# Reordering ScalarE's program in layers 0 and 2 of a graph kernel: copy and rectification of finished tiles, and the shifts

**Trace summary.** The page is one execution under the profiler, slowest core; times in us unless marked ns, Lnnn a source line. Parts: engine busy times, 40 slices in busy tenths (PEclk is TensorE's granted clock), DMA queues, the critical chain, the costliest instruction groups (busy, mean ns, idle before and its releaser), DMA issues.

```text
span 5563.8 us, 49219 instructions
## 1 busy us (share of the span) xinstructions
PE 3768.0 (68%) x14733; PEld 2718.8 (49%) x14734; DVE 2549.2 (46%) x6947; ACT 986.5 (18%) x2731; POOL 3525.1 (63%) x3842
## 2 busy tenths in 40 slices
PE   6867666666555555588976666666565666557999
PEld 6755444444344333356754444444444444445666
DVE  7888566655444444444443333333333222224434
ACT  6514333332000000023321100000100000005221
POOL 7857777776777777710017777777677777763232
PEclk9989888777877777799987878777778777778999
DMA  3435444443333333300013333333344333335221
GB/s 89 126 91 158 113 113 114 113 114 102 104 104 105 105 106 105 105 20 30 20 45 107 110 112 111 112 111 112 106 130 116 105 106 105 105 96 192 81 94 55
DMA packets 288448, 562.68 MB, mean 101 GB/s; under 512 B 87123, under 2 KB 174148, under 8 KB 288050
## 3 DMA queue, kind: packets, MB, share of 16 engines
q0 software_dynamic: 168496, 457.67, 29.0%
q1 hardware_dynamic: 112566, 95.01, 5.5%
q10 hardware_dynamic: 7118, 6.83, 0.5%
HBM read 500.53 MB, written 61.72 MB: 101 GB/s over the span
## 4 chain that ended last, share of the span: by engine, by line
POOL 43%; PE 18%; issue 14%; DMA 1%; DVE 1%; ACT 0%; SPq 0%; DVEq 0%; POOLq 0%; ACTq 0%
POOL WORK L684 42%; PE PSA L1140 4%; PE PSA L1126 4%; PE PSA L1036 3%; PE PSA L1052 3%; PE PSA L977 1%; DMA WORK<-tab,SRC 1%; PE PSA L853 1%; PE PSA L989 1%; PE PSA L1094 1%; POOL slots_x L755 1%; PE PSA L961 0%; PE PSA L1109 0%; PE PSA L1024 0%; DVE XIN L2027 0%
## 5 line engine op out<-in xcount | busy, mean ns | idle before, releaser
L684 POOL DMA_INDIRECT WORK<-tab,SRC x3240 | 3074.6, 949 | 1545.1 <-issue 958.8
L853 PE MATMUL PSA<-WORK,XIN 128*128 128x256 f32 x3928 | 1380.0, 514 | 960.2 <-DMA WORK<-tab,SRC 795.3
L1689 DVE TENSOR_TENSOR ACC<-ACC,PSA 64x256 f32 x1664 | 696.1, 418 | 2043.0 <-PE PSA L853 2024.6
L853 PEld LDWEIGHTS PSA<-WORK,XIN 128*128 128x128 f32 x3928 | 963.1, 256 | 1330.7 <-DMA WORK<-tab,SRC 928.2
L853 PE MATMUL PSA<-WORK,XT 128*128 128x256 f32 x2552 | 875.5, 503 | 583.4 <-DMA WORK<-tab,SRC 492.8
L853 PEld LDWEIGHTS PSA<-WORK,XT 128*128 128x128 f32 x2552 | 609.3, 249 | 822.8 <-DMA WORK<-tab,SRC 609.3
L1218 ACT ACTIVATE WORK<-PSA 128x256 f32<-128x256 f32 x98 | 37.0, 378 | 1309.1 <-PE PSA L961 1307.2
L1662 DVE TENSOR_TENSOR XIN<-PSA,DST 128x512 f32<-128x512 f32 x378 | 256.6, 680 | 2.4 <-issue 1.6
L1140 PE MATMUL PSA<-ACC,WORK 128*128 128x256 f32 (+1 forms) x1024 | 230.3, 379 | 0.0
L1126 PE MATMUL PSA<-WORK,ACC 128*128 128x489 f32 (+1 forms) x512 | 213.5, 578 | 0.4 <-ACT WORK L1448 0.4
L1140 PEld LDWEIGHTS PSA<-ACC,WORK 128*128 128x128 f32 (+1 forms) x1024 | 185.7, 185 | 31.4 <-issue 3.5
(11 more groups left out here) (312 smaller groups left out, 3775.7 us busy)
## 6 DMA issues: line engine op xcount, KB each, us to landing
WORK<-tab,SRC POOLq DMA_INDIRECT x3240
ACC<-in_L_ffn_w SPq DMA_DIRECT2D x16, 1024.0 KB
tab<-WORK SPq DMA_DIRECT2D x98, 128.0 KB, 1.8
slots_x<-FILL SPq DMA_DIRECT2D x4, 2080.0 KB, 23.2
ACC<-slots_x SPq DMA_DIRECT2D x8, 910.0 KB
tab<-ACC SPq DMA_DIRECT2D x49, 128.0 KB, 1.8
WORK<-tab SPq DMA_DIRECT2D x49, 128.0 KB, 2.2
before_y<-X SPq DMA_DIRECT2D x7, 896.0 KB, 4.2
```

The source lines that it names most:

```text
L684: po.indirect_dma_start(out=rows[:, 0:width], out_offset=None, in_=tab[:, :], in_offset=bass.IndirectOffsetOnAxis(ap=SRC[:, c:c + 1].bitca ...
L853: last = pe.matmul(PS[h][:, 0:D], chosen[:, j * P:(j + 1) * P], rows[:, 0:D], start=(j == 0), stop=(j == Q - 1))
L1689: return ve.tensor_tensor(rows, rows, PS[h][half, 0:D], ALU.add)
```

**Timings so far.**

| what | value |
|---|---|
| median of three runs (lowest to highest) | 5561.62 us (5561.55 to 5566.82) |
| the profiled execution: its time, its span | 5565.5 us, 5563.8 us |
| busy, share of the span: PE, DVE, ACT, POOL | 68%, 46%, 18%, 63% |
| chain that ended last: POOL, PE, issue | 43%, 18%, 14% |
| idle of GpSimd until VectorE freed slots, 440 to 1350 us | 7.3 us in 24 waits, longest 0.3 us |
| idle of GpSimd until the last store of layer 0's table | 20.4 us, once |
| idle of TensorE's product of a tile (L893) until ScalarE's copy, 440 to 1350 us | 91.1 us in 42 waits |
| idle of ScalarE's root (L1205) until VectorE, 440 to 1350 us | 473.2 us in 186 waits |

**Reference program.**

```python
def _gcn_layer(x, W, b, src, dst, norm, n_nodes):        # layers 0 and 1
    xt = x @ W
    msg = xt[src] * norm[:, None]
    agg = jax.ops.segment_sum(msg, dst, num_segments=n_nodes)
    return jax.nn.relu(agg + b)
...
deg_out = jax.ops.segment_sum(edge_weight, src, num_segments=N_NODES)
deg_in = jax.ops.segment_sum(edge_weight, dst, num_segments=N_NODES)
norm = edge_weight * jax.lax.rsqrt(deg_out[src] * deg_in[dst] + EPS)
h6 = _gcn_layer(h5_all, W6, b6, src, dst, norm, N_NODES)
h7 = _gcn_layer(h6, W7, b7, src, dst, norm, N_NODES)
...
def gcn_conv(h, W, b):                                    # layers 2 and 3
    m = (h @ W)[src] * norm[:, None]
    return jax.ops.segment_sum(m, dst, num_segments=n) + b
x1 = gcn_conv(x, W1, b1)
x1 = x1 / jnp.maximum(jnp.linalg.norm(x1, axis=-1, keepdims=True), 1e-12)
x2 = gcn_conv(x1, W2, b2)
```

**Change tried.** In layer 0, ScalarE's loop over the groups now has the copy of a tile two groups further up and the rectification three groups further up: at step g it copies the tile of group g+2 and rectifies that of group g+1, where it copied that of g and rectified that of g-2. The roots (g+3) and the scales (g+2) keep their places, so they stand behind another tile's copy or rectification in the program. In layer 2 the copy of a tile stands in front of the shift of a node tile in the same step. No instruction is added or removed.

```diff
@@ -1238,11 +1238,10 @@
                     roots(g + 3)
                 if g + 2 < NGR:
                     scale_selection(g + 2)
-                if g in EARLY:
-                    copy_early(0, EARLY[g])
-                if g - 2 in EARLY:
-                    rectify(EARLY[g - 2])
-            rectify(TAIL - 1)
+                if g + 2 in EARLY:
+                    copy_early(0, EARLY[g + 2])
+                if g + 1 in EARLY:
+                    rectify(EARLY[g + 1])
             for t in range(TAIL, NT):
                 copy_early(0, t)
             for t in range(TAIL, NT):
@@ -1350,10 +1349,10 @@
             for g in range(NGR):
+                if g in EARLY:
+                    copy_early(2, EARLY[g])
                 if g < NT:
                     shift_node(g)
-                if g in EARLY:
-                    copy_early(2, EARLY[g])
                 if g - 2 in EARLY:
                     length(EARLY[g - 2])
```

**Predicted.** The prediction took GpSimd's issue of gathers as the bound. It added 0 us for layer 2, 3 to 8 at group 46 and 2 at the layer's end, 5 to 10 us in all, giving 5568 us, range 5560 to 5580.

**Effect.**

| | before | after |
|---|---|---|
| median of 15 runs each | 5561.55 us | 5575.78 us |
| the profiled execution: its time, its span | 5565.5 us, 5563.8 us | 5578.18 us, 5576.5 us |
| GpSimd's longest wait for a slot after 380.6 us | 0.3 us | 12.5 us |
| TensorE's granted clock over the first 147.2 us of GpSimd's gathering from group 19 on | 0.94 | 0.81 |

The account below looks back on a forecast made before the run.

Parts of the forecast that it names:

- The bound, GpSimd's gathers at 5.0 us a group: Where the change acts, GpSimd's issue of gathers was said to set the pace, a group of four taking 5.0 us.
- the predicted zero: In layer 2 the copy merely stops waiting behind a shift, off the path of GpSimd's gathers: 0 us.
- The place of the loss, group 46: In layer 0's catch-up, group 46 needs group 38's slot with 6 us of slack; 3 to 8 us of GpSimd's time lost.
- The cost of a tile, "1.5 to 2.5 us of it not hidden": For each of six tiles (groups 16 to 37) in layer 0, 1.5 to 2.5 us not hidden, 9 to 15 us in all.
- That ScalarE's wait would hold later groups' roots and scales: In layer 0 ScalarE stands still for TensorE's transposes and products before the next groups' roots and scales; no separate size.
- The layer's end, "about 2 us": At layer 0's end the last group's scale follows the last copy, some 3 us later, its product about 2 us later.
- The sum: Whole kernel: 0 for layer 2, 3 to 8 us at group 46, 2 at the layer's end, together 5 to 10 us.
- Within 0.2%: Whole kernel: the case that the time stays within 0.2% of before, chance 0.74.
- the case that got 0.22: Whole kernel: the case that it becomes slower by over 0.2%, chance 0.22.

**Why the prediction was right on the place and short on the size.**

**The main cause.** In layer 0 ScalarE's rectification of a tile now stands in front of a root that VectorE needs, and waits for the tile's product by the weights. While the queue catches up with rows that have already landed, and the 19 row slots shrink to eight, this held VectorE six times, 17.6 us in all. The slot that group 46 needs came 18.0 us later, 6.2 us were to spare, and GpSimd, whose issue of gathers sets the pace, stood still 12.5 us where 0.3 is usual, so 12.2 us were lost. With the order changed for those six tiles alone GpSimd stood still 11.75 us at the same place, and the kernel took 5575.5 us against 5566.3; with it changed for the forty others (and in layer 2) it never waited over 0.3 us for a slot and took 5566.6.

**The bound, GpSimd's gathers at 5.0 us a group: right.** Between 700 and 1000 us GpSimd was busy 226.85 us against 226.88 before, though ScalarE stood still there at every tile. Layer 2's part alone measured 5566.7 us against 5566.3: the predicted zero, within an interval of -4 to +6 us.

**The place of the loss, group 46: right.** It was worked out from the eight ring slots, VectorE's pace and a slack of 6 us. With the order changed for only two or three of the six tiles VectorE was 3.9 and 4.1 us late, less than the slack, and GpSimd did not wait.

**The cost of a tile, "1.5 to 2.5 us of it not hidden": the step that failed.** It was 18.0 us / 6 = 3.0 us a tile, so the loss was 12.2 us and not 3 to 8. The chain was priced with a product of 1.97 us and a tile product of 1.13 us, rows at full clock. In five of the six tiles TensorE did the tile product in 2.08 us. At each of these the granted clock was 0.50 over the tile product, which is the lower level, 1.2 GHz; TensorE had stood still 1.9 us for a scale just before the group's product. ScalarE's wait was then 6.3 to 6.4 us and VectorE's 3.1 to 4.0. In the sixth tile the clock stayed at 1.00 (2.4 GHz), and the waits were 3.83 and 0.57 us. So 1.5 to 2.5 us was too much for a tile at full clock and too little for one at the lower: that the estimate came as near as it did was luck. The Trainium skill, TensorE: Matmul & The Clock Gate, What's actually happening, names just these two levels, full and half rate; this trace agrees, with 1.00 and 0.50. Six tiles of the fast kind would be some 6 x 0.57 = 3.4 us, less than the slack of 6.2, and cost nothing: an estimate, since no run holds the clock up. The low clock came with the moved rectifications: over the first 147.2 us of the catch-up it was 0.94 before, 0.93 with the copies alone moved, 0.90 with three tiles moved, and 0.81 with the six and in the kernel after.

**That ScalarE's wait would hold later groups' roots and scales: right, but it was put on the copy and the rectification alike.** With the copy alone moved up for all tiles of layer 0, VectorE waited for no root in the catch-up, GpSimd had no long wait, and the kernel took 5570.0 us against 5566.3 (ratio 0.9999 to 1.0018). The Trainium skill, PSUM — Partial Sum Buffer, Engine vs sequencer instructions, says that ScalarE's queue is strictly first in, first out. The trace agrees: at one tile of the catch-up the root came at 456.48 us, behind the rectification at 456.20 us, though its input had been written by 453.45 us.

**The layer's end, "about 2 us": not refuted, and not shown.** GpSimd's wait for the last store of the table was 20.62, 22.30 and 22.45 us in the three profiled kernels whose last copy stands further up, mean 21.8, and 20.45, 20.59, 18.96, 18.68 and 20.36 us in the five whose last copy does not, mean 19.8. That is one execution each, and in the pair of before and after the difference was 0.2 us. That 12.2 + 2.0 comes to the 14.2 us of the medians is no proof: the interval is 8 to 17 us, and the kernel with the forty later tiles moved, which has this part, measured 0.3 us more than before, -3 to +7 by its interval.

**The sum.** Predicted were 5 to 10 us and 5568 us; measured were 14.2 us and 5575.8 us. The sum has a slip as well: 9 to 15 us of delay less 6 us of slack is 3 to 9 us and not 3 to 8, so 5 to 11 us in all. The range, 5560 to 5580, held it. Within 0.2% had been put at 0.74; by the estimated ratio, 0.23%, the case that got 0.22 came true, though the interval reaches down to 0.15%.

**What to carry to other kernels.**

Putting an instruction that waits earlier in an in-order engine's program doesn't bring it forward; it holds what stands behind it. Ask who wants that, and with what slack in the stretch where the slack is smallest, which here was the change from a deep ring to a shallow one during the catch-up, not the steady state. A chain of matmuls that stands behind new waits should be priced at TensorE's lower clock too: here its price was 3.83 us at the one and 6.39 us at the other, with 6.2 us to spare for six of them.

**What the runs showed of the hardware that was not expected.**

One and the same chain cost VectorE either next to nothing, at a granted clock of 1.00, or 3.4 us, at 0.50 over its last part: in the kernel with three tiles moved ScalarE waited 3.83 us at the tile of group 28, in the kernel with all moved 6.39 us. Over the first 147.2 us of the catch-up the mean granted clock fell from 0.94 to 0.81, with TensorE busy for as long (104.6 us against 104.4) on fewer matmul records (350 against 412). Idle gaps of 1.9 us ahead of a product stood both in front of products at full clock and of those where it fell, so what decided between the two is left open.
